# A graph layer's segment sum: the first dense layer of a block one step later, and all one-hots on VectorE

## The diff under test

The first layer of a block runs one step later, behind group 9: step b does block b - 2, step 1 none, and block 10 is done behind the loop, partly ahead of and partly between the last transposes. VectorE forms the inverses of block b - 1 behind group 9 in one visit, with two batches of one-hots between the second and the third part, and makes the batch of groups 12 to 15 itself; GpSimd makes none. The block statistics of VectorE follow groups 12 and 15. The address of an accumulator window is worked out ahead of the waits. The loads of xT move behind part 2 of the ring. The second assignment to `READ_AT` stays, so its value is that of before.

```diff
-AT_INVERSE, AT_HIDDEN, AT_STATISTICS = (8, 9, 10), 14, 16
+AT_VISIT, AT_STATISTICS = 9, (12, 15)
-MAKE_FIRST = {-1: [(0, 1)], 0: [(0, 2)], 4: [(0, 4)], 5: [(1, 0)], 14: [(1, 1), (1, 2)]}
-MAKE_AT = {3: [(0, 4)], 6: [(1, 0)], 14: [(1, 1), (1, 2)]}
-POOLS = 3
-OWN = GPB - 4
+MAKE_FIRST = {-1: [(0, 1)], 0: [(0, 2)], 4: [(0, 3), (0, 4)], 9: [(1, 0), (1, 1)], 13: [(1, 2)]}
+MAKE_AT = {2: [(0, 3), (0, 4)], 9: [(1, 0), (1, 1)], 13: [(1, 2)]}
+READ_AT = {2: (0, 4, 10), 9: (0, 10, 17), 13: (1, 0, 4)}
 READ_AT = {1: (0, 4, 8), 6: (0, 8, 12), 9: (0, 12, 17), 14: (1, 0, 4)}
...
                     if x_too and k == 2:
                         load_x(b)
-                if x_too and not last:
-                    load_xT(b)
+                    if xT_too and k == 2:
+                        load_xT(b - 1)
...
-            def pool_hots(b):
...
-            with pool.If(fl == 0):
-                for d in range(NB - 1):
-                    pool.wait_ge(s_dloc, 3)
-                    pool.wait_ge(s_seg, d * GPB + BATCHES[POOLS][1])
-                    pool_hots(d + 1)
-                    dense(d)
-            with pool.Else():
-                with pool.Fori(0, NB - 1) as d:
-                    dense(d)
+            with pool.Fori(0, NB - 1) as d:
+                dense(d)
...
-                with act.Fori(0, NB - 1) as d:
-                    dense(d, fast=True)
+                mean_and_counts(0, fast=True)
+                with act.Fori(1, NB - 1) as d:
+                    mean_and_counts(d, fast=True)
+                    hidden_block(d - 1)
...
-                    if j == AT_HIDDEN:
-                        hidden(b - 1)
+                    if visit and j == AT_VISIT:
+                        hidden(b - 2)
...
-                step(0, False)
-                with pe.Fori(1, NB) as b:
-                    step(b, True)
+                step(0, False, False)
+                step(1, True, False)
+                with pe.Fori(2, NB) as b:
+                    step(b, True, True)
...
             d = NB - 1
+            pe.wait_ge(s_hbs, 1)
+            pe.wait_ge(s_xT, 16 * d)
+            for j in range(2):
+                hidden_x(d - 1, j, xT[:, :], ps_h[j])
 
             pe.wait_ge(s_final, 1)
...
-            hidden_x(d, 0, xT_end[:, 0:NPB])
+            for j in range(2):
+                hidden_e(d - 1, j, ps_h[j])
...
-            hidden_x(d, 1, xT_end[:, 0:NPB])
+            pe.wait_ge(s_xl, 32)
+            pe.matmul(seg[3][:, :], w1x[:, 0:P], xT_end[:, 0:NPB], start=True, stop=False)
+
+            pe.wait_ge(s_hs, 2 * d + 1)
+            pe.matmul(ps_h[0][:, :], w1x[:, P:2 * P], xT_end[:, 0:NPB], start=True, stop=False)
...
-            for j in range(2):
-                hidden_e(d, j)
+            hidden_e(d, 0, seg[3])
+            hidden_e(d, 1, ps_h[0])
...
-                    dve.wait_ge(s_hs, 2 * d + 2)
+                    if not isinstance(d, int) or d:
+                        dve.wait_ge(s_mTs, d)
...
             def add_group(b, j, at, final=False):
 
+                window = acc[:, ds(at, W)]
+                dve.lower_ap(window)
                 dve.wait_ge(s_acc, b * GPB + j + GPB)
                 dve.wait_ge(s_seg, b * GPB + j + 1)
-                window = acc[:, ds(at, W)]
...
+                    if dense and j == AT_VISIT:
+                        block_inverse(b - 1, 0)
+                        block_inverse(b - 1, 1)
                     for ahead, batch in (MAKE_AT if dense else MAKE_FIRST).get(j, []):
...
-                    if dense and j in AT_INVERSE:
-                        block_inverse(b - 1, AT_INVERSE.index(j))
-                    if dense and j == AT_STATISTICS:
-                        block_statistics(b - 1, 0)
-                        block_statistics(b - 1, 1)
+                    if dense and j == AT_VISIT:
+                        block_inverse(b - 1, 2)
+                    if b >= 2 and j in AT_STATISTICS:
+                        block_statistics(b - 2, AT_STATISTICS.index(j))
...
+            block_statistics(d - 1, 0)
             dve.wait_ge(s_mTl, 1)
             dve.tensor_copy(meanT_last[:, :], seg[2][0:F, 0:LAST_N]).then_inc(s_mTls, 1)
+            block_statistics(d - 1, 1)
```

More of the change, by code:

```diff
@@ L48 @@
 assert GPB * GE * NB * P <= E * P and E * NPB // N // GE == GPB
-assert MARGIN <= AT_INVERSE[0] and AT_INVERSE[-1] < AT_HIDDEN < AT_STATISTICS
+assert MARGIN <= AT_VISIT < AT_STATISTICS[0] < AT_STATISTICS[1]
 assert NG == 2 * PAIRS and 0 < REST <= min(PARTS[0][1], FIRST, BATCHES[0][1]) and ACC_W >= N + W
@@ L215, in gnn_kernel @@
         s_oh = sem("s_oh")
-        s_ohp = sem("s_ohp")
-        s_ohd = sem("s_ohd")
         s_pad = sem("s_pad")
@@ L322, in load_last_x, with next_step @@
                 sp.dma_start(x_last[0:LAST_N, :], x[NB * NPB:N, :]).then_inc(s_xl, 16)
-            def next_step(b, x_too, last):
+            def next_step(b, x_too, xT_too, last):
                 for k, (a, z) in enumerate(PARTS):
@@ L334, in next_step @@
                         load_x(b)
-                if x_too and not last:
-                    load_xT(b)
+                    if xT_too and k == 2:
+                        load_xT(b - 1)
             fl = on_flag(sp)
             with sp.If(fl == 0):
-                next_step(0, False, False)
+                next_step(0, False, False, False)
                 load_last_x()
-                with sp.Fori(1, NB - 1) as b:
-                    next_step(b, True, False)
-                next_step(NB - 1, True, True)
+                next_step(1, True, False, False)
+                with sp.Fori(2, NB - 1) as b:
+                    next_step(b, True, True, False)
+                next_step(NB - 1, True, True, True)
             with sp.Else():
@@ L407, in centre @@
                                    b2c[0:n, :].unsqueeze(1).broadcast_to([n, q, DX]), ALU.add).then_inc(s_xc, 1)
-            def pool_hots(b):
[L412 to L421, removed]
-            with pool.If(fl == 0):
-                pool_hots(0)
             pool.wait_ge(s_b2c, 1)
@@ L489, in hidden_out, with mean_and_counts @@
                 act.activation(hT[:, j, at], src, ACT.Identity, bias=hb[:, j:j + 1]).then_inc(s_hs, 1)
-            def dense(d, fast=False):
+            def mean_and_counts(d, fast=False):
                 act.wait_ge(s_x, 16 * d + 16)
@@ L501, in dense, with hidden_block @@
                 ins.then_inc(s_rowsc, 1)
+            def hidden_block(d):
                 for j in range(2):
@@ L508, in _ @@
             with act.If(fl == 0):
-                with act.Fori(0, NB - 1) as d:
-                    dense(d, fast=True)
+                mean_and_counts(0, fast=True)
+                with act.Fori(1, NB - 1) as d:
+                    mean_and_counts(d, fast=True)
+                    hidden_block(d - 1)
             with act.Else():
                 act.wait_ge(z_fill, 1)
-                with act.Fori(0, NB - 1) as d:
-                    dense(d)
+                with act.Fori(0, NB - 2) as d:
+                    mean_and_counts(d)
+                    hidden_block(d)
+                mean_and_counts(NB - 2)
             d = NB - 1
@@ L525, in _ @@
                 hidden_out(2 * d + j + 1, j, seg[j][:, 0:LAST_N], slice(NB * NPB, N))
-            for j in range(2):
-                hidden_out(2 * d + j + 3, j, ps_h[j][:, :], slice(d * NPB, NB * NPB))
+            for j, bank in enumerate((seg[3], ps_h[0])):
+                hidden_out(2 * d + j + 3, j, bank[:, :], slice(d * NPB, NB * NPB))
             act.wait_ge(s_mv, 2)
@@ L567, in _, with warm_up @@
         def _(pe):
-            def warm_up(n):
+            def warm_up(n, bank=ps_h[0]):
                 for _ in range(n):
-                    pe.matmul(ps_h[0][:, :], warm[:, 0:P], warm[:, :], start=True, stop=True)
+                    pe.matmul(bank[:, :], warm[:, 0:P], warm[:, :], start=True, stop=True)
             def sum_group(ps, rows, onehots, done):
@@ L594, in group @@
             def group(b, j):
[L596 to L600, removed]
+                pe.wait_ge(s_oh, b * GPB + j + 1)
                 pe.wait_ge(s_acc, b * GPB + earlier_user(j) + 1 + GPB)
@@ L628, in hidden_of_u, with hidden_x, hidden_e @@
                 ins.then_inc(s_hb, 1)
-            def hidden_x(d, j, rows):
+            def hidden_x(d, j, rows, bank):
                 pe.wait_ge(s_hs, 2 * d + j + 1)
-                pe.matmul(ps_h[j][:, :], w1x[:, j * P:(j + 1) * P], rows, start=True, stop=False)
-            def hidden_e(d, j):
+                pe.matmul(bank[:, :], w1x[:, j * P:(j + 1) * P], rows, start=True, stop=False)
+            def hidden_e(d, j, bank):
                 pe.wait_ge(s_mTs, d + 1)
-                pe.matmul(ps_h[j][:, :], w1e[:, j * P:(j + 1) * P], meanT[:, :], start=False,
+                pe.matmul(bank[:, :], w1e[:, j * P:(j + 1) * P], meanT[:, :], start=False,
                           stop=True).then_inc(s_h, 1)
@@ L645, in hidden @@
                 for j in range(2):
```

(22 more changed lines are left out.)

## The program it belongs to

```python
sums = segment_sum(edge_attr, col, num_segments=n)          # n = 6250, 96 features
cnt = segment_sum(ones, col, num_segments=n)
e_aggr = sums / maximum(cnt, 1.0)
h = concatenate([x, e_aggr, u[batch]], axis=1) @ W1 + b1     # 128 + 96 + 64 -> 256
mu, var = mean(h, axis=0), mean((h - mu) ** 2, axis=0)
h = relu((h - mu) * rsqrt(var + BN_EPS) * gamma + beta)
x = layernorm(x + h @ W2 + b2)                               # 256 -> 128
```

## The kernel as it stood

| | |
|---|---|
| time, median of 3 runs | 224.34 us (224.01 to 225.7) |
| profiled execution | 224.18 us, its span 222.3 us |
| TensorE matmuls | 195.1 us busy, 88% |
| VectorE | 131.2 us, 59% |
| GpSimd | 107.9 us, 49% |
| ScalarE | 81.0 us, 36% |
| mean granted TensorE clock | 0.975 |
| DMA | 52.50 MB, mean 236 GB/s |

### Its profile

The page is one execution under the profiler, slowest core; times in us unless marked ns, Lnnn a source line. Parts: engine busy times, 40 slices in busy tenths (PEclk is TensorE's granted clock), DMA queues, the critical chain, the costliest instruction groups (busy, mean ns, idle before and its releaser), DMA issues.

```text
span 222.3 us, 9747 instructions
## 1 busy us (share of the span) xinstructions
PE 195.1 (88%) x3679; PEld 150.2 (68%) x3679; DVE 131.2 (59%) x477; ACT 81.0 (36%) x224; POOL 107.9 (49%) x85
## 2 busy tenths in 40 slices
PE   6897699989998998989989899898999499899960
PEld 1586685949668495784948759395784454798960
DVE  2875474755746577374764747567471326578783
ACT  2000232505243150433404343151433214899961
POOL 8550904737445394544837447384453500035451
PEclk9999999999999999999999999999999959999996
DMA  5999997995959869597895959959690000013323
GB/s 123 355 341 377 364 317 266 312 365 173 382 189 372 314 214 374 176 389 254 275 368 181 379 202 338 356 175 376 186 326 29 10 3 0 0 70 123 141 107 139
DMA packets 34115, 52.50 MB, mean 236 GB/s; under 512 B 1742, under 2 KB 29256, under 8 KB 34096
## 3 DMA queue, kind: packets, MB, share of 16 engines
q1 hardware_dynamic: 33222, 51.72, 67.6%
q10 hardware_dynamic: 874, 0.55, 0.9%
HBM read 49.07 MB, written 3.20 MB: 235 GB/s over the span
## 4 chain that ended last, share of the span: by engine, by line
PE 51%; DVE 13%; issue 11%; POOL 11%; ACT 5%; DVEq 3%; ACTq 0%; POOLq 0%
PE seg L605 31%; POOL meanT L430 11%; PE ps_h L638 10%; PE seg L748 6%; DVE inv_rows L898 4%; DVE acc L921 3%; ACT cnt_rows L500 2%; ACT ring L538 2%; PE ps_h L633 2%; DVE stats L904 1%; DVEq L911 1%; DVEq L921 1%; DVE onehot L800 1%; DVE ring L1052 1%; ACT ring L546 1%
## 5 line engine op out<-in xcount | busy, mean ns | idle before, releaser
L605 PEld LDWEIGHTS seg<-onehot,ring 128*64 128x64 f32 (+1 forms) x3328 | 102.7, 126 | 22.7 <-issue 11.6
L605 PE MATMUL seg<-onehot,ring 128*33 128x66 f32 (+1 forms) x3328 | 108.8, 225 | 10.1 <-DVE acc L921 7.0
L921 DVE TENSOR_TENSOR acc<-acc,seg 97x40 f32 x208 | 39.5, 190 | 62.2 <-PE seg L605 46.4
L489 ACT ACTIVATE hT<-ps_h,hb 128x512 f32 (+1 forms) x24 | 16.5, 688 | 70.8 <-PE ps_h L638 70.8
L430 POOL TENSOR_TENSOR meanT<-acc,inv_rows 96x512 f32<-96x512 f32 x11 | 23.4, 2125 | 34.5 <-DVE inv_rows L898 34.5
L416 POOL TENSOR_TENSOR onehot<-iota,dloc 128x640 f32<-128x640 f32 x12 | 15.1, 1262 | 38.4 <-PE seg L605 35.5
L800 DVE TENSOR_TENSOR onehot<-ps_ft,dloc 128x640 f32<-128x640 f32 (+1 forms) x48 | 32.3, 692 | 1.5 <-issue 1.5
L500 ACT ACTIVATE cnt_rows<-acc 1x512 f32 x33 | 20.7, 628 | 24.4 <-DVE acc L921 24.1
L638 PE MATMUL ps_h<-meanT,w1e 96*128 96x512 f32 x48 | 23.8, 617 | 3.2 <-POOL meanT L430 3.2
L454 POOL TENSOR_TENSOR xc<-y,yrs 128x512 f32 (+1 forms) x11 | 11.4, 1039 | 29.3 <-DVE yrs L1060 29.3
L748 PE MATMUL seg<-w2c,ring 128*128 128x128 f32 (+1 forms) x196 | 24.3, 280 | 0.9 <-DVE ring L1041 0.7
(11 more groups left out here) (99 smaller groups left out, 112.2 us busy)
## 6 DMA issues: line engine op xcount, KB each, us to landing
ring<-in_edge SPq DMA_DIRECT2D x37, 776.0 KB, 6.2
ring<-in_edge SPq DMA_DIRECT2D x12, 970.0 KB, 6.0
x_blk<-in_x SPq DMA_DIRECT2D x12, 256.0 KB, 6.4
out<-xc SPq DMA_DIRECT2D x12, 256.0 KB, 2.1
xT<-in_xt SPq DMA_DIRECT2D x11, 256.0 KB, 4.5
D<-in_dst_rows SPq DMA_DIRECT2D x1, 416.0 KB
dcols<-in_dst_cols SPq DMA_DIRECT2D x1, 374.0 KB, 7.7
xT_end<-in_xt SPq DMA_DIRECT2D x1, 309.0 KB
```

The source lines that it names most:

```text
L489: act.activation(hT[:, j, at], src, ACT.Identity, bias=hb[:, j:j + 1]).then_inc(s_hs, 1)
L605: ins = pe.matmul(seg[BANKS[j]][a:z, 0:WM], ring_s[j][s][:, a:z], streamed, start=s == 0, stop=s == SLOTS - 1)
L921: ins = dve.tensor_tensor(window, window, seg[BANKS[j]][0:R, 0:W], ALU.add)
```

## Expected

TensorE was taken to bound the steps, with VectorE nearly as full, at 12.65 us a step. From 224.3 us, 9.8 saved (7.4 in ten steps, 2.4 in the first dense step) and 4.5 added gave 219.0 us, range 215.5 to 223.0.

## Measured

Change in run time: -5.3%.

The changed kernel takes 211.81 us (median of 4 runs, 211.70 to 214.08), the kernel before 224.18 us beside it: a ratio of 0.9465, 95% interval 0.9384 to 0.9547. The forecast was 219.0 us, range 215.5 to 223.0; the gain is more than twice the forecast one.

A forecast was written before the change was run, and what follows sets the result against it.

The forecast's parts named there:

- TensorE bounds the steps, and its waits go: Between first and last steps: TensorE sets the time; 1.1 us a step of waits for VectorE's adds, 0.30 for GpSimd's mean.
- A step can't be shorter than 8.35 + 3.96 = 12.31 us: TensorE's work per step: 17 groups take 8.35 us and one block's four first-layer matmuls 3.96, against a 13.39 us step.
- VectorE, with a batch more, holds the step at 12.65 us: In each step, VectorE with one more batch (0.8 us) is nearly as full as TensorE, so a step takes 12.65 us.
- Ten steps save 7.4 us: Ten steps, each 0.74 us shorter, save 7.4 us.
- x lands after 4.4 us because the queue is drained, and the counts come in time: Block's x load, ahead of part 2's: lands in 4.4 us; visit starts about 1.4 us after group 9, ends in time.
- The way in which it would have become slower: x lands after 6.4 us, counts hold the visit 3.4 us, steps take 13.4 us: 226.5 us; slower had chance 0.11.
- The first dense step saves 2.4 us: First dense step loses its block but not VectorE's visit: about 11 us, 2.4 us saved.
- The last block at the end costs 4.5 us: Last block moves to the end, where a matmul's record takes 0.98 us, not 0.49: 4.5 us added.

## Afterwards

### Why the prediction was wrong

The forecast was 219.0 us, and the kernel took 211.8. It got faster because TensorE, which sets the time in the twelve steps, stopped waiting in them: its period fell from 13.42 to 12.09 us, and the waits for VectorE's adds and GpSimd's means from 10.2 us to 0.2. Taken one after the other by runs, the parts are:

| kernel | time, us | step by step |
|---|---|---|
| before | 224.1 | |
| one-hots all on VectorE, addresses ahead | 228.7 | +4.7 |
| and the first layer one step later | 223.3 | -5.4 |
| and TensorE's first layer and VectorE's inverse together behind group 9 | 217.9 | -5.5 |
| and one-hots and statistics spread (the change) | 211.8 | -6.1 |

Three of the parts carry the gain, in this order each 5 to 6 us: the mean is there a step ahead; VectorE's inverse starts while TensorE does matmuls that need no bank from it; and its other work no longer piles up behind groups 14 and 16. In another order the shares would differ, as the second needs its place: with TensorE's first layer put back behind group 14, the statistics behind 16 and the inverse left behind 9, the kernel took 242.6 us.

Point by point:

- *TensorE bounds the steps, and its waits go.* Right. The chain of waits between 60 and 110 us went from 74% on TensorE's two largest lines to 98.7% on its three.
- *A step can't be shorter than 8.35 + 3.96 = 12.31 us.* This is the step of the sum that failed first. Unbroken steps take 11.89 us: 8.26 for 17 groups and 3.62 for the four first-layer matmuls, start to start. The forecast added two records' shown times of 1.98 us; in the unbroken row the next matmul starts 1.81 us behind the start of such a record, so an overlap was counted as time, twice. For the same reason a wait cost about twice what it showed (0.58 us for 0.30 at the mean), so taking the waits away gave back more than their idle time.
- *VectorE, with a batch more, holds the step at 12.65 us.* Too high: 12.09 us on average. VectorE is busy for 80.1 of the 108.8 us of nine periods, and with that batch on GpSimd again the kernel took 211.6 us, the same, so VectorE had the room. What counted was when its work came, and the forecast had no term for spreading the one-hots and statistics, which is worth 6.1 us.
- *Ten steps save 7.4 us.* Nine periods alone saved 12.0. This term holds 4.6 of the miss of 7.2 us, the last block (below) 2.5. A step was taken 0.56 us too long: 0.34 of it was the room that the forecast gave VectorE (12.65 against 12.31), 0.22 the bound itself (12.31 against 12.09).
- *x lands after 4.4 us because the queue is drained, and the counts come in time.* Right enough: 4.7 us in the median (that the emptied queue is the reason was not tested), and the visit starts 1.9 us behind group 9 (forecast 1.4) and ends before TensorE needs group 10's bank again. The way in which it would have become slower, x landing after 6.4 us, did not come.
- *The first dense step saves 2.4 us.* The two stretches around the nine periods sum to -2.58 us, but not for the reason given, so the number came out by luck. VectorE's visit, with no first layer over it in step 1, stopped nobody: TensorE itself stood for 2.27, 1.17 and 1.69 us in "issue" in steps 1 and 2, and the first of these gaps (28.50 to 30.76 us) lay over most of the visit (28.68 to 31.90 us).
- *The last block at the end costs 4.5 us.* It costs 2.0. The forecast took half clock for it and gave no sum for the 4.5. The two matmuls that come first are near half clock, the lower level of 1.2 GHz (four records in 3.36 us, start to start, granted clock 0.53), but then the clock is back, and what stands behind them is faster than before.

Busy times of PE, PEld, DVE, ACT and POOL, granted clock (PEclk), DMA share and GB/s by stretch, the end of the kernel before:

```profile
177.65:180.20 2.55, 2.55 (x7) 1.42 (x8) 1.29 (x6) 0.00 (x0) 0.00 (x0) 0.50 0.02 6
180.20:183.00 2.80, 2.80 (x8) 1.70 (x7) 0.36 (x2) 0.59 (x1) 0.00 (x0) 0.50 0.00 0
183.00:185.70 2.70, 2.70 (x9) 1.44 (x7) 0.57 (x5) 1.39 (x3) 0.00 (x0) 0.83 0.00 0
```

and of the changed kernel:

```profile
163.00:166.30 3.30, 3.30 (x4) 1.19 (x5) 0.00 (x0) 0.00 (x0) 0.60 (x2) 0.53 0.02 5
166.30:169.00 2.70, 2.70 (x13) 1.62 (x12) 1.62 (x7) 0.79 (x2) 0.00 (x0) 0.94 0.00 0
169.00:173.20 4.20, 4.20 (x16) 2.02 (x14) 1.86 (x9) 2.34 (x5) 0.00 (x0) 1.00 0.00 0
```

From the transposes to the warm-up the end took 8.08 us at 0.50 to 0.83 of the clock; now it takes 6.85 us at 0.94 to 1.00, with two more matmuls in it. The moved block so gets back 1.2 us of its cost in this run. That its first matmuls brought the clock back is not shown: with only pause and inverse together behind group 9, the same matmuls stand ahead, and the stretch took 7.80 us, its first 3.2 us at a granted clock of 0.65.

### What to carry to other kernels

Count the bound of a pipelined engine from start to start in a stretch where it doesn't wait, not by adding shown durations; for the same reason a wait costs more than its shown idle time. Where a slower engine must do a long piece of work that holds up small urgent ones, put it under a stretch in which the fast engine needs nothing of it, and spread the rest of its work: here each of the two was worth about 5.5 to 6 us, and with the long piece away from that stretch the kernel was 30 us slower. A part that loses in the old order (all one-hots on VectorE and addresses ahead, 4.7 us slower) can be free in another: there it didn't matter which engine made that batch (211.8 and 211.6 us).

### What the runs showed of the hardware

- Straight code ahead of a loop came with gaps on TensorE. Step 1 now stands outside the loop, and the chain of waits shows TensorE idle with nothing to wait for:

```profile
22.98 5.51 PE seg L586 x180
28.50 2.27 issue
30.76 3.78 PE seg L586 x119
34.54 1.17 issue
35.71 3.77 PE seg L586 x118
39.49 1.69 issue
```

  The first gap lies inside a group, behind some 180 matmul records where group 16 and ten more groups have 176, so it is no wait on a semaphore, which stands ahead of a group; later passes of the loop have none. All six kernels with step 1 outside the loop show such gaps, 6.1 to 7.1 us in all; the two with it inside show 2.4 and 1.2 us. The trace links them to a queue that moves instructions: packets of it, of 16 KB each, end at 29.25, 34.21 and 39.81 us, and TensorE goes on 1.4 to 1.5 us later each time, while the DMA engines were busy for most of these stretches. The idle time of 2.59 us behind the loop ends in the same way, 1.6 us behind a packet that ends at 161.39 us. That the gaps are loads of code is argued from this, not shown by a run. The Trainium skill, page "Runtime: NRT & Kernel Launch", section "Instruction fetch mechanics", says that instructions are fetched in blocks of 16 KiB, the next one while the current one runs, and that the cost of crossing a boundary is mostly hidden; the size of the packets agrees (ten, 0.16 MB, over the run), but if the gaps are these loads, their time was not hidden here.

- The clock after an idle time is not the same in each run of like code. Behind the loop TensorE stood for 2.6 to 3.1 us in all variants that do the last block there. The same two matmuls (four records) behind it took 3.56 us in the changed kernel (granted clock 0.53, idle for 2.59 us before), 2.57 us with only pause and inverse together behind group 9 (0.74, 2.76 us), and 1.96 us with the addresses behind the waits (1.00, 2.88 us), in one profiled run of each. That is a spread of 1.6 us which the length of the idle time doesn't explain; the cause stays open.
